# Layer 2 of a graph network: VectorE scales and measures the older groups before it aggregates the newest one

## What was changed

VectorE's parts of one step stand in another order in the program. The lags, the buffers, the waits and the work itself are the same. In step k it used to do aggregate(k-3), scale(k-5), measure(k-4); now it does scale(k-5), measure(k-4), aggregate(k-3).

```diff
@@ layer2_ends, VectorE @@
-                edge_rings(dve, sh, (3, aggregate), (5, scale), (4, measure))
+                edge_rings(dve, sh, (5, scale), (4, measure), (3, aggregate))
```

## What the kernel has to compute

```python
h = features @ W_neigh.T + b_neigh
h_src = h[src]
edge_feats = abs(h[dst] - h_src)
new_h = concatenate([h_src, edge_feats]) @ W_edge.T + b_edge
s = (h + segment_sum(new_h, dst)) / maximum(cnt, 1)
z = concatenate([features, s]) @ W_lin.T + b_lin
x = layernorm(x + z)
```

## Baseline

| what | value |
|---|---|
| median of three runs | 2273.95 us |
| profiled execution | 2272.75 us, its span 2271.0 us |
| busy share of the span | TensorE matmul 63%, VectorE 71%, ScalarE 56%, GpSimd 60% |
| `layer2_ends`: first gap matmul, first scatter | 1639.77 us, 1661.49 us |
| last `scale` on VectorE starts | 1801.06 us |
| last scatter on GpSimd starts, and takes | 1809.89 us, 0.98 us |
| first gather of the next stage starts | 1813.81 us |
| scatters | 98 of 1039 ns mean |

### Its profile

The page is one execution under the profiler, slowest core; times in us unless marked ns, Lnnn a source line. Parts: engine busy times, 40 slices in busy tenths (PEclk is TensorE's granted clock), DMA queues, the critical chain, the costliest instruction groups (busy, mean ns, idle before and its releaser), DMA issues. The chain is left out here.

```text
span 2271.0 us, 35267 instructions
## 1 busy us (share of the span) xinstructions
PE 1441.7 (63%) x8142; PEld 1093.2 (48%) x8275; DVE 1610.4 (71%) x5772; ACT 1278.8 (56%) x4370; POOL 1363.2 (60%) x1376
## 2 busy tenths in 40 slices
PE   0299999978856656627775216777799637666400
PEld 0188888867842222227664115777565424333200
DVE  7577878877948999979998554555478648888500
ACT  0088988874534545439998226776522237777500
POOL 2577777755777777500000777777546677776277
PEclk9999999999977888769998558998799867778655
DMA  7278888766621111116775327777533268888311
GB/s 254 99 203 233 234 236 237 231 184 181 198 85 47 44 44 43 30 38 219 248 243 181 97 85 240 256 255 237 183 90 101 61 205 241 254 262 245 101 45 44
DMA packets 331157, 369.61 MB, mean 163 GB/s; under 512 B 39286, under 2 KB 224739, under 8 KB 330608
## 3 DMA queue, kind: packets, MB, share of 16 engines
q1 hardware_dynamic: 290224, 286.90, 40.4%
q0 software_dynamic: 40768, 80.87, 13.1%
HBM read 210.02 MB, written 160.50 MB: 163 GB/s over the span
## 5 line engine op out<-in xcount | busy, mean ns | idle before, releaser
L1893 POOL DMA_INDIRECT x<-e_y,by_end_store_at x98 | 96.5, 985 | 330.7 <-DVE e_y L686 303.0
L1064 ACT ACTIVATE d_y<-d_u,d_shift,d_norm_inv 128x128 f32<-128x128 f32 x586 | 243.9, 479 | 0.2 <-issue 0.2
L662 DVE BATCH_NORM_STATS2 d_norm_stats<-d_u 128x6 f32<-128x128 f32 (+1 forms) x782 | 170.5, 281 | 6.8
L2031 POOL DMA_INDIRECT h<-e_y,by_start_store_at x98 | 101.8, 1039 | 79.1 <-issue 43.3
L1084 DVE SCALAR_TENSOR_TENSOR d_u<-d_summed,d_x 128x512 f32<-128x512 f32 x196 | 131.6, 671 | 22.3 <-PE d_summed L1030 12.8
L2323 POOL DMA_INDIRECT last<-e_y,e_store x98 | 96.3, 983 | 76.4 <-DMA last<-h_y 46.8
L1050 ACT ACTIVATE d_x_t<-d_turned 128x512 f32<-128x512 f32 x196 | 113.9, 581 | 48.0 <-PE d_turned L1018 47.8
L1372 POOL DMA_INDIRECT x<-e_y,by_end_store_at x98 | 97.0, 990 | 64.8 <-DVE e_y L686 34.4
L2309 POOL DMA_INDIRECT e_xa<-h,by_end_own_at x98 | 107.8, 1100 | 46.4 <-issue 25.5
L1556 POOL DMA_INDIRECT at_xb<-x,by_end_other_at x98 | 115.6, 1180 | 29.9 <-issue 29.9
L1556 POOL DMA_INDIRECT at_xa<-x,by_end_own_at x98 | 112.7, 1150 | 32.5 <-issue 29.2
(11 more groups left out here) (446 smaller groups left out, 5154.2 us busy)
## 6 DMA issues: line engine op xcount, KB each, us to landing
d_x<-x SPq DMA_DIRECT2D x291, 256.0 KB, 4.8
x<-d_y SPq DMA_DIRECT2D x194, 256.0 KB, 2.2
h<-d_y SPq DMA_DIRECT2D x97, 256.0 KB, 3.8
h_h<-h SPq DMA_DIRECT2D x97, 256.0 KB, 5.1
last<-h_y SPq DMA_DIRECT2D x97, 256.0 KB, 4.3
edge_table<-so_table SPq DMA_DIRECT2D x2, 3234.0 KB
so_table<-edge_attr SPq DMA_DIRECT2D x2, 3136.0 KB
own_ends<-p_own SPq DMA_DIRECT2D x24, 256.0 KB, 3.1
```

What stands on the lines that cost most here:

```text
L662: last = dve.bn_stats(nm["stats"][0:p, s, j, :], rows[:, j, :])
L1064: last = act.activation(y[0:p, s, j, 0:128], u[0:p, s, j, :], ACT.Identity, scale=norm["inv"][0:p, s, j:j + 1], bias=shift[0:p, s, j:j + 1])
```

## Expected

TensorE was taken to set 6.29 us a step before, a loop through TensorE and VectorE 6.9 us after. Steps 13 us, first steps 4, drain credit 4: 13 us slower, 2287 us, range 2280 to 2292 us.

## Timing with the edit

New time over old: 1.0039, so close to no change.

The changed kernel takes 2283.05 us, the median of nine runs (2277.91 to 2286.71), against 2274.12 us (2271.28 to 2276.8) of the kernel before in nine runs beside it: 1.0039 times as long, 95% interval 1.0029 to 1.0048. It is slower by 8.9 us, inside the predicted range of 2280 to 2292 us.

What follows compares the result with a forecast made beforehand.

Steps and rivals of the forecast that it cites:

- What was forecast to bind before the change: In the changed stage, TensorE sets the pace: matmuls busy 49.79 of 50 us, 6.29 us a step.
- The main cause: Measure(g) put ahead of aggregate(g+1) closes a loop through VectorE and TensorE, 6.9 us a step instead of 6.29.
- The term of the steps: In the regular steps, the loop takes 6.9 us instead of 6.29, costing 13 us over some 22 steps.
- The early loss: In the stage's first steps, aggregate(1) now waits for combine(0), which loses another 4 us.
- The credit at the end: In the drain, scale comes a whole step sooner after its mean and the scatters catch up, saving 4 us.
- The sum: Over the stage, 13 + 4 - 4 = 13 us slower, all on the path since the next stage waits for scatters.
- The way to the other side: Loop does not bind, step stays 6.29 us, earlier row hand-over gives 2269 us; faster by over 0.2%: chance 0.05.

## Looking back

### Why the prediction was right, and where its terms were off

**What was forecast to bind before the change, TensorE's own work at 6.29 us a step, did.** With one matmul of 0.86 us taken from each group, the step of the kernel before fell from 6.29 to 5.44 us and the kernel by 20 us (ratio 0.9912).

**The main cause was forecast and is shown.** The change makes VectorE read a finished output bank (the part called measure) before it aggregates the next group. That bank is filled by TensorE from the mean that VectorE wrote last, behind a matmul that waits for the numerator that VectorE makes just ahead of that mean. So numerator(g), own-row matmul, combine(g), measure(g), scan and numerator(g+1) follow each other with nothing to overlap them, and the loop takes 6.66 us a step instead of TensorE's 6.29. That is 7.75 us in 21 steps, and 1.16 us more in the one behind them. Three runs show that it is this loop. The same matmul left out of the changed kernel leaves its step at 6.66 us. Scale moved to the front with measure left behind the aggregation gives a ratio of 1.0007 (0.9997 to 1.0016) and 6.30 us a step. Measure put ahead with scale last, so that combine also waits for scale, gives 7.83 us a step and 1.0187. In the changed kernel itself VectorE waits 21.3 us in the stage for combine and TensorE's weight loads 24.2 us for the numerator, where neither wait shows before the change.

**The term of the steps was mis-sized.** The forecast had 6.9 us a step, 0.6 us over TensorE's 6.29, and 13 us in 22 steps; measured were 6.66 us, 0.37 us over it, and 8.9 us. Of these, 1.16 us came from the last step, which the forecast took for one like the others; 22 regular steps would have cost 8.1 us. The forecast's terms against a step of 6.70 us of the changed kernel:

| term of the loop | forecast | measured |
|---|---|---|
| numerator's end to the own-row matmul's start | 0.3 | 0.06 |
| own-row matmul's start to combine's end | 3.02 | 3.13 |
| combine's end to measure's start | inside the 0.1 for handovers | 0.12 |
| measure to the scan's start | 1.41 | 1.34 |
| scan to the next numerator's end | 2.07 | 2.05 |
| sum | 6.9 | 6.70 |

The fault is the first. The forecast put down 0.3 us for the wait and the weights and had no row for it; the trace shows weight load and matmul starting together 0.06 us after the numerator's end. Of the 0.24 us saved, 0.11 us comes back in the second term, since the own-row pair took that much longer after its wait. A small error per step counts 22 times. What the loop costs is a difference of two periods, 0.37 us of 6.66, so that 0.24 us too much in the loop, under 4% of it, is two fifths of the 0.61 us a step that was forecast.

**The early loss** was put at 4 us since the second aggregation now waits for the first combine. Measured from the first gap matmul to mean(1) it is 0.36 + 3.38 = 3.7 us; the 3.38 us are that wait, in which VectorE stands idle for 3.6 us. The 0.36 us lie ahead of it.

**The credit at the end** was 4 us, because each group's scale comes a step sooner after its mean. It was 5.0 us: in the changed kernel mean(23) is followed by the scale of group 22, before the change by that of group 21, and the scatters after it are fewer by a group.

**The sum** was 13 us and the stage grew by 7.6 us in the two profiled executions, the kernel by 8.9 us in nine runs of each (interval of the ratio 1.0029 to 1.0048, that is 6.6 to 10.9 us). The stage explains the measured difference within that interval; the 1.3 us beyond it stay open. The errors of the three terms did not cancel: each made the stage shorter than forecast. What kept the time in the range is that the mechanism and its sign were right, and to a small part luck, for 2281.7 us, which the stage alone gives, is near the lower end of 2280 us.

**The way to the other side** was that combine would end early enough behind scale for the loop not to bind, with the step left at 6.29 us. It did not happen: in the step shown VectorE stood idle for 0.76 us after 1.37 us of scale until combine had ended. Not all of that counts. For a step of 6.29 us the loop would have had to be shorter by 0.37 us.

Combine could not have gone ahead of the own-row matmul, which stands before it in TensorE's program. The Trainium skill, PSUM — Partial Sum Buffer, section Engine vs sequencer instructions, says that matmuls start and complete in program order. The trace agrees, but does not put it to the test: combine's first matmul starts at 1717.54, after the own-row matmul that started at 1716.58, and the mean that combine needs ended only at 1717.25.

### What to carry to other kernels

The order of a software pipeline's parts on one engine is part of its dependences, even when lags, buffers and waits stay the same: if a part that reads another engine's answer comes ahead of the next piece of work that could cover the wait, the round trip is paid in every step. Before moving a part, write down each chain from a group's write back to the next group's same write, through all engines in their program orders, and compare its length with the busiest engine's step; in the kernels run here the step was the larger of the two. Where an engine is full for 6.29 us of a step, a chain of 6.66 us cost 0.37 us a step, and after that work taken from the full engine gained nothing in the steps. Look at the first and the last steps too: here they took 3.7 us and gave 5.0 us back, against 8.9 us in the steps between.

### What the runs showed of the hardware that was not expected

TensorE took up a matmul 0.06 us after the VectorE operation that released it had ended, with the weight load and matmul starting together at 1716.58. The own-row pair and the bias row behind it then lay 0.96 us apart (1716.58 to 1717.54) where they lie 0.86 us apart in an unbroken stream (1718.55 to 1719.41 in the kernel before), so a break in the stream cost TensorE 0.1 us beside the wait itself. The added time lies in the own-row pair, which took 1.13 us instead of 1.02. Whether it is the load of its weights, which in the unbroken stream ran during the matmul before, no run here tells.

TensorE's busy share hid most of the change. Two windows of 20 whole steps, from mean(2) to mean(22), first in the kernel before and then in the changed one (length, then busy time of TensorE's matmuls and weight loads, VectorE, ScalarE and GpSimd, granted clock, DMA share, GB/s):

```profile
1658.69:1784.58 125.89, 125.36 (x532) 75.71 (x541) 103.62 (x300) 33.47 (x80) 82.18 (x79) 1.00 0.34 95
```

```profile
1663.16:1796.50 133.34, 130.37 (x540) 73.99 (x540) 105.63 (x301) 34.12 (x82) 90.06 (x80) 1.00 0.30 90
```

The same matmuls took 5.9% longer, but their busy share fell only from 99.6% to 97.8%: of the 7.45 us that the 20 steps grew, 5.0 us are shown as busy and 2.4 us as idle. One reason is that a matmul is shown busy until its modelled end, 1.02 us for a pair of which the next follows 0.86 us behind, which covers a short gap. The Trainium skill, Perfetto Trace Analysis, section Identifying the Most-Contended Engine, says that matmul busy share is not a good measure of how close a kernel is to roofline, and names the busy share of weight loads as one of two better ones. The trace agrees: that one fell from 60.1% to 55.5%, by 7.7%.
